# Retention and mixture-of-experts block: state-query products and their sums halved by heads, small steps moved to ScalarE, a new order on every engine

## What was changed

`apply` and `reduce` work on one half of the heads, on 512 columns, and are called four times each for a block. `qs`, their buffer, is now two, one for each block, so that `take_inter` and `apply` of block 1 no longer wait for sums of block 0. `prefix` of block 1 waits for `apply` of its own half. `x_shift` and `x_eps` go from VectorE to ScalarE, as does `x_spread` of block 1 from GpSimd. The lists of all engines are reordered, and the zero products are placed anew: 9 of `warm.0` where 6 were, 7 of `warm.1` where 13 were. The unused sum of heads on TensorE goes.

```diff
-        warm.0 warm.0 warm.0 warm.0 warm.0 warm.0 centre_wk centre_wv project.0.0 centre_wq project_v.0 project.0.1
-        project_v.1 project.1.0 sum_kv prefix.0.0.0 prefix.0.0.1 project.1.1 prefix.0.1.0 centre_wo prefix.0.1.1
-        turn_q prefix.1.0.0 prefix.1.0.1 prefix.1.1.0 turn_ret.0.0 inter project_out.0.0 prefix.1.1.1 turn_ret.0.1
-        warm.1 warm.1 project_out.0.1 warm.1 warm.1 warm.1 warm.1 warm.1 warm.1 warm.1 warm.1 turn_xm.0.0 turn_xm.0.1
-        warm.1 warm.1 warm.1 route.0 turn_ret.1.0 gate.0.0 turn_ret.1.1 up.0.0 up.0.1 gate.0.1 gate.0.2
...
+        warm.0 warm.0 warm.0 warm.0 warm.0 warm.0 warm.0 centre_wk centre_wv project.0.0 centre_wq project_v.0
+        project.0.1 warm.0 project.1.0 warm.0 sum_kv prefix.0.0.0 project.1.1 project_v.1 prefix.0.0.1 prefix.0.1.0
+        prefix.0.1.1 turn_q centre_wo inter prefix.1.0.0 turn_ret.0.0 prefix.1.0.1 project_out.0.0 prefix.1.1.0 warm.1
+        warm.1 turn_ret.0.1 project_out.0.1 prefix.1.1.1 turn_xm.0.0 warm.1 warm.1 warm.1 warm.1 turn_xm.0.1 warm.1
+        route.0 gate.0.0 up.0.0 turn_ret.1.0 turn_ret.1.1 gate.0.1 up.0.1 gate.0.2 up.0.2 project_out.1.0
...
-        rotate_sum.0.0 x_shift.0 x_stats.1 table_dve.0.1 x_eps.0 x_aggr.1 outer_dve.0.0.1 rotate.0.1 x_recip.1
-        rotate_sum.0.1 mask_kv x_eps.1 x_shift.1 apply.0.0 rotate.1.1 reduce.0.0 rotate_sum.1.1 head_var.0.0 apply.0.1
-        head_recip.0.0 reduce.0.1 scale_heads.0.0 head_var.0.1 apply.1.0 head_recip.0.1 scale_heads.0.1 reduce.1.0
-        y_recip.0.0 apply.1.1 y_recip.0.1 first_residual.0.0 first_residual.0.1 reduce.1.1 ln2_recip.0.0 ln2_recip.0.1
-        norm_x1.0.0 norm_x1.0.1 head_var.1.0 head_var.1.1 xm_high_dve.0.0 xm_high_dve.0.1 xm_low.0.0 xm_low.0.1
...
+        x_recip.0 rotate_sum.0.0 x_stats.1 rotate.0.1 x_aggr.1 outer_dve.0.0.1 rotate_sum.0.1 mask_kv x_recip.1
+        apply.0.0.0 rotate.1.1 reduce.0.0.0 apply.0.0.1 rotate_sum.1.1 reduce.0.0.1 apply.0.1.0 head_var.0.0
+        apply.0.1.1 head_recip.0.0 reduce.0.1.0 scale_heads.0.0 reduce.0.1.1 apply.1.0.0 head_var.0.1 reduce.1.0.0
+        head_recip.0.1 apply.1.0.1 scale_heads.0.1 y_recip.0.0 apply.1.1.0 first_residual.0.0 reduce.1.0.1
+        reduce.1.1.0 y_recip.0.1 ln2_recip.0.0 first_residual.0.1 norm_x1.0.0 apply.1.1.1 ln2_recip.0.1
+        xm_high_dve.0.0 norm_x1.0.1 reduce.1.1.1 xm_high_dve.0.1 xm_low.0.0 xm_low.0.1 head_var.1.0 head_var.1.1
...
-        outer_pool.1.0.1 outer_pool.1.1.0 outer_pool.1.1.1 gate_low.0 up_low.0 up_low.1 gate_low.1 hot_weights.0
...
+        outer_pool.1.1.0 gate_low.0 outer_pool.1.1.1 up_low.0 up_low.1 gate_low.1 hot_weights.0 combine.0
...
-        qs = sb("qs", [P, R, D * (DH + 1)])
+        qs = [sb("qs0", [P, R, D * DH]), sb("qs1", [P, R, D * (DH + 1)])]
...
 prefix
-                    pe.wait_ge(sems["qs_done"], r + 1)
+                    pe.wait_ge(*applied(0, r, h))
...
+            def x_shift(b):
...
+                activate(shift[b][:, :], x_mv[b][:, :, 0], Identity, bias=root_eps[:, :], scale=-D ** -0.5
+                         ).then_inc(sems["shift_done"], 1)
...
 take_inter
                 act.wait_ge(sems["inter_ps"], 1)
-                for r in range(R):
-                    act.wait_ge(*summed(0, r))
...
+            def apply(b, r, h):
+
+                for t in range(h + 1):
+                    dve.wait_ge(sems["pre_ps"], upto("pre_ps", b, r * HALVES + t + 1))
+                dve.wait_ge(*rotated(b, QUERIES))
+                of_half = slice(h * HH, (h + 1) * HH)
+                terms = qs[b][:, r, :].rearrange("p (h v u) -> p h v u", h=H, v=DH)
+                tt(terms[:, of_half, :, 0:DH], state[r][:, half(h)].rearrange("p (h v u) -> p h v u", v=DH, u=DH),
+                   heads(qk[b][QUERIES][:, r, :])[:, of_half, :].unsqueeze(2).broadcast_to([P, HH, DH, DH]), ALU.mult
+                   ).then_inc(sems["applied"], 1)
+
+            def reduce(b, r, h):
+
+                dve.wait_ge(*applied(b, r, h))
...
+                cols = slice(h * HH * DH, (h + 1) * HH * DH)
+                terms = qs[b][:, r, :].rearrange("p (n u) -> p n u", n=D)
+                nc.vector.tensor_reduce(result(b, r)[:, cols], terms[:, cols, :], AX, ALU.add).then_inc(sems["summed"], 1)
```

More of the change, by code:

```diff
@@ L40 @@
 KEYS, QUERIES = 0, 1
-SUM_ON_PE = ()
 ROOT_ON_ACT = (("y", 0), ("ln2", 0), ("y2", B - 1))
@@ new lines @@
+        gate.0.7 spread.0.1 up.0.6 up.0.7 spread.0.2 turn_xm.1.0 turn_xm.1.1 down.0.1.1 spread.0.3 gate.0.8 down.0.0.1
+        down.0.1.0 spread.0.4 route.1 spread.0.5 down.0.2.0 down.0.2.1 gate.1.0 down.0.3.0 gate.1.1 up.0.8 spread.0.6
+        down.0.3.1 gate.1.2 down.0.4.1 spread.0.7 down.0.4.0 turn_comb.1 up.1.0 up.1.1 spread.1.0 down.0.5.0
+        down.0.6.0 gate.1.3 spread.1.1 up.1.2 gate.1.4 down.0.5.1 spread.1.2 gate.1.5 down.0.6.1 down.0.7.0 down.0.8.0
+        spread.1.3 down.0.7.1 down.0.8.1 gate.1.6 spread.1.4 down.1.0.1 up.1.3 gate.1.7 down.1.0.0 spread.1.5 up.1.4
@@ L92 @@
+        down.1.1.1 down.1.1.0 spread.1.6 up.1.5 gate.1.8 up.1.6 spread.1.7 down.1.2.1 up.1.7 down.1.3.1 up.1.8
+        down.1.2.0 down.1.3.0 down.1.4.0 down.1.5.0 down.1.6.0 down.1.7.0 down.1.8.0 down.1.4.1 down.1.5.1 down.1.6.1
+        down.1.7.1 down.1.8.1
     """,
     act="""
-        sqrt_table.0 take_w.0 take_w.1 take_v.0.0 take_v.0.1 take_v_ps take_k up_high.0 take_v.1.0 take_wo take_v.1.1
-        gate_high.0 head_square.0.0 head_root.0.0 head_square.0.1 take_qt take_ret.0.0 head_root.0.1 take_inter
@@ L96 @@
[L96 to L100, removed]
@@ L101 @@
-        take_comb.1 take_c.1.0 silu.1.2 take_c.1.1 silu.1.3 take_c.1.2 take_c.1.3 silu.1.4 take_c.1.4 silu.1.5
-        silu.1.6 take_c.1.5 take_c.1.6 silu.1.7 silu.1.8 take_c.1.7 sqrt_table.1 y2_root.1.0 y2_root.1.1
+        sqrt_table.0 take_w.0 take_w.1 take_v.0.0 x_eps.0 take_v_ps x_shift.0 take_v.0.1 x_spread_act.1 take_v.1.0
+        take_k take_v.1.1 gate_high.0 x_shift.1 x_eps.1 up_high.0 head_square.0.0 take_qt head_root.0.0 take_inter
+        head_square.0.1 take_wo take_ret.0.0 head_root.0.1 var_y.0.0 y_root.0.0 take_ret.0.1 var_x1.0.0 var_y.0.1
@@ new lines @@
+        ln2_root.0.0 y_root.0.1 head_square.1.0 gate_high.1 var_x1.0.1 ln2_root.0.1 up_high.1 head_square.1.1
+        head_root.1.0 head_root.1.1 silu_table silu.0.0 take_ret.1.0 tanh.0 take_ret.1.1 softmax.0 silu.0.1 silu.0.2
+        var_y.1.0 silu.0.3 var_y.1.1 silu.0.4 take_comb.0 var_x1.1.0 silu.0.5 var_x1.1.1 take_c.0.0 take_c.0.1
+        silu.0.6 take_c.0.2 xm_high.1.0 xm_high.1.1 take_c.0.3 silu.0.7 take_c.0.4 silu.0.8 take_c.0.5 tanh.1
+        softmax.1 silu.1.0 silu.1.1 take_c.0.6 take_c.0.7 take_comb.1 take_c.1.0 silu.1.2 silu.1.3 take_c.1.1 silu.1.4
@@ L103 @@
+        take_c.1.2 silu.1.5 take_c.1.3 silu.1.6 take_c.1.4 take_c.1.5 silu.1.7 take_c.1.6 take_c.1.7 silu.1.8
+        sqrt_table.1 y2_root.1.0 y2_root.1.1
     """,
     dve="""
-        make_sel x_stats.0 wv_head_sums x_aggr.0 table_dve.0.0 x_spread.0 centre_wv_heads rotate.0.0 x_recip.0
-        rotate_sum.0.0 x_shift.0 x_stats.1 table_dve.0.1 x_eps.0 x_aggr.1 outer_dve.0.0.1 rotate.0.1 x_recip.1
-        rotate_sum.0.1 mask_kv x_eps.1 x_shift.1 apply.0.0 rotate.1.1 reduce.0.0 rotate_sum.1.1 head_var.0.0 apply.0.1
@@ L113 @@
[L113 to L117, removed]
+        make_sel table_dve.0.0 x_stats.0 wv_head_sums x_aggr.0 centre_wv_heads table_dve.0.1 x_spread.0 rotate.0.0
@@ new lines @@
+        xm_high_dve.0.0 norm_x1.0.1 reduce.1.1.1 xm_high_dve.0.1 xm_low.0.0 xm_low.0.1 head_var.1.0 head_var.1.1
+        head_recip.1.0 head_recip.1.1 scale_heads.1.0 logits.0 scale_heads.1.1 best.0 best_index.0 one_hot.0
+        score_gap.0 hidden.0.0 hidden.0.1 hidden.0.2 first_residual.1.0 hidden.0.3 first_residual.1.1 hidden.0.4
+        hidden.0.5 norm_x1.1.0 norm_x1.1.1 xm_low.1.0 xm_low.1.1 hidden.0.6 logits.1 best.1 best_index.1 score_gap.1
+        hidden.0.7 one_hot.1 hidden.0.8 hidden.1.0 hidden.1.1 y2_stats.0.0 y2_stats.0.1 hidden.1.2 hidden.1.3
@@ L118 @@
+        y2_aggr.0.0 hidden.1.4 y2_aggr.0.1 y2_centre.0.0 y2_centre.0.1 hidden.1.5 hidden.1.6 hidden.1.7 hidden.1.8
+        y2_stats.1.0 second_residual.0.0 y2_aggr.1.0 second_residual.0.1 y2_centre.1.0 y2_stats.1.1 y2_recip.1.0
+        y2_aggr.1.1 y2_centre.1.1 y2_recip.1.1 second_residual.1.0 second_residual.1.1
     """,
     pool="""
-        tables make_heads make_ident make_centre pads table_pool.1.0 table_pool.1.1 make_upto outer_pool.0.0.0
-        x_spread_pool.1 outer_pool.0.1.0 outer_pool.0.1.1 rotate_pool rotate_pool_sum outer_pool.1.0.0
@@ L122 @@
-        outer_pool.1.0.1 outer_pool.1.1.0 outer_pool.1.1.1 gate_low.0 up_low.0 up_low.1 gate_low.1 hot_weights.0
-        combine.0 combine_low.0 y_rstd.1.0 y_rstd.1.1 ln2_rstd.1.0 ln2_rstd.1.1 weigh.0.1 weigh.0.2 weigh.0.3
-        weigh.0.4 weigh.0.5 hot_weights.1 combine.1 combine_low.1 weigh.0.6 weigh.0.7 weigh.0.8 weigh.1.1 weigh.1.2
-        weigh.1.3 weigh.1.4 weigh.1.5 y2_rstd.0.0 weigh.1.6 weigh.1.7 weigh.1.8 y2_rstd.0.1
```

(75 more changed lines are left out.)

21 lines of the change are left out of this document (1 added, 20 removed).

## The computation

```python
x = x + _layernorm(_L0_attn_ref(_layernorm(x), WQ, WK, WV, WO, gamma, beta))
x = x + _layernorm(_L0_ffn_ref(_layernorm(x), router_w, router_bias, up_proj, gate_proj, down_proj,
                               sh_gate, sh_up, sh_down))
...
# attention: 16 heads of width 8, 256 positions, width 128
Q, K = xpos_rotate(Q), xpos_rotate(K)
QK = jnp.einsum('bihd,bjhd->bhij', Q, K)
R = jnp.einsum('bhij,bjhd->bihd', QK * D[None], V)     # D[h,i,j] = scale_h ** (i - j) for j <= i
y = group_norm(R.reshape(b, s, d), gamma, beta, h) @ WO
...
# experts: 16 of hidden width 64, the best 2 of each token, and a shared one of width 128
hidden = jax.nn.silu(gate_all) * up_all
out = jnp.einsum('nk,nkd->nd', combine, down_all) + sh_hidden @ sh_down.T
```

## Baseline

| | us |
|---|---|
| time, median of 3 runs (62.52 to 63.15) | 63.0 |
| time of the profiled execution | 62.88 |
| its span, slowest core | 61.0 |
| spans of the 8 cores | 57.6 to 61.0 |
| TensorE busy | 52.1 (85%) |
| VectorE busy | 38.6 (63%) |
| ScalarE busy | 31.6 (52%) |
| GpSimd busy | 37.7 (62%) |

### Profiler output for the unedited kernel

How to read it: one execution, slowest core, us unless ns; L and a number is a source line. 1 busy time by engine, 2 the same in 40 slices (tenths; PEclk the granted TensorE clock), 3 DMA queues, 4 the chain that set the end, 5 groups by cost and what they waited for, 6 DMA issues and landing times.

```text
span 61.0 us, 1153 instructions; the slowest of 8 cores (57.6 to 61.0 us)
## 1 busy us (share of the span) xinstructions
PE 52.1 (85%) x324; PEld 45.7 (75%) x324; DVE 38.6 (63%) x125; ACT 31.6 (52%) x99; POOL 37.7 (62%) x65
## 2 busy tenths in 40 slices
PE   2989999999399999139999999999999999999400
PEld 2978799653242679039999998999999999999300
DVE  0346998959998999999452184638031546095950
ACT  4501141634523988919282598939764557674200
POOL 5895509999999921940006158895867867975000
PEclk9999999999999999995555699999999999999999
DMA  0888989700000000000000000000000000000022
GB/s 0 181 227 201 262 282 293 263 15 0 0 0 0 0 5 11 0 0 5 0 0 0 0 0 0 0 5 11 0 0 0 0 0 0 0 0 11 0 86 86
DMA packets 1158, 2.97 MB, mean 49 GB/s; under 512 B 128, under 2 KB 384, under 8 KB 1152
## 3 DMA queue, kind: packets, MB, share of 16 engines
q1 hardware_dynamic: 1152, 2.89, 16.9%
HBM read 2.63 MB, written 0.26 MB: 47 GB/s over the span
## 4 chain that ended last, share of the span: by engine, by line
PE 58%; DVE 23%; DMA 6%; issue 6%; DVEq 1%; SPq 1%; ACT 0%
PE state L601 7%; DMA second<-in_second 6%; DVE qs L874 5%; PE state L533 4%; PE state L534 4%; PE state L535 4%; PE state L590 3%; PE bank_v L601 3%; DVE ret_sb L888 3%; PE state L466 3%; PE bank_q L533 2%; PE bank_m L601 2%; PE bank_q L535 2%; PE bank_q L534 2%; PE bank_v L456 2%
## 5 line engine op out<-in xcount | busy, mean ns | idle before, releaser
L742 ACT ACTIVATE cbc<-state 128x256 f32<-128x256 f32 x16 | 6.1, 383 | 5.6 <-PE state L590 5.6
L767 POOL TENSOR_TENSOR kv<-qk,v 128x512 f32<-128x512 f32 x7 | 7.3, 1065 | 2.2 <-ACT v L639 2.2
L466 PE MATMUL state<-kv,upto_now 128*128 128x512 f32 x16 | 7.7, 593 | 0.0
L1147 POOL TENSOR_TENSOR hid<-part,cbc 128x256 f32<-128x256 f32 x8 | 5.8, 732 | 1.8 <-DVE part L983 0.9
L1147 POOL TENSOR_TENSOR part<-sil,cbc 128x256 f32<-128x256 f32 x8 | 5.8, 733 | 1.6 <-ACT cbc L742 1.0
L533 PE MATMUL state<-xm_hi,w_up 128*128 128x256 f32 x18 | 6.3, 347 | 0.0
L983 DVE TENSOR_TENSOR hid<-state,part 128x256 f32<-128x256 f32 x8 | 3.2, 421 | 4.7 <-PE state L535 3.0
L601 PE MATMUL state<-w_down,hid 128*128 128x128 f32 x36 | 5.8, 278 | 0.0
L534 PE MATMUL state<-xm_hi,w_up 128*128 128x256 f32 x18 | 5.4, 302 | 0.0
L590 PE MATMUL state<-comb_t,sel 128*128 128x256 f32 x16 | 5.4, 337 | 0.0
L535 PE MATMUL state<-xm_lo,w_up 128*128 128x256 f32 x18 | 5.3, 297 | 0.0
(11 more groups left out here) (191 smaller groups left out, 162.2 us busy)
## 6 DMA issues: line engine op xcount, KB each, us to landing
g_in<-in_gates SPq DMA_DIRECT2D x1, 584.0 KB, 8.0
u_in<-in_ups SPq DMA_DIRECT2D x1, 576.0 KB, 9.0
w_down<-in_downs SPq DMA_DIRECT2D x1, 576.0 KB, 9.9
third<-in_third SPq DMA_DIRECT2D x1, 320.0 KB, 5.6
second<-in_second SPq DMA_DIRECT2D x1, 257.0 KB, 3.9
first<-in_first SPq DMA_DIRECT2D x1, 256.0 KB, 2.8
result<-x SPq DMA_DIRECT2D x2, 128.0 KB, 1.7
```

Source lines behind the costliest of these rows:

```text
L466: mm(state[r][:, half(h)], upto_now[:, :], kv[b][r][h][:, :], start=True, stop=True).then_inc(sems["pre_ps"], 1)
L767: return engine.tensor_tensor(kv[b][r][h][:, :].rearrange("p (h v u) -> p h v u", v=DH, u=DH), k.unsqueeze(2).broadcast_to([P, HH, DH, DH] ...
L1147: tt(dst[:, :], other[:, :], cbc[n - 1][:, :], ALU.mult).then_inc(weight_used(b, n)[0], 1)
```

## Timing with the edit

The edit saved 7.3% of the run time.

| | before | after |
|---|---|---|
| time, median of 4 runs each, us | 62.83 (62.52 to 63.15) | 58.33 (58.03 to 59.55) |
| ratio to before, 95% interval | 1 | 0.927 (0.911 to 0.942) |
| profiled execution: time, span of slowest core, us | 62.88, 61.0 | 58.10, 56.2 |
| spans of the 8 cores, us | 57.6 to 61.0 | 55.5 to 56.2 |
| TensorE, VectorE, ScalarE, GpSimd busy, us | 52.1, 38.6, 31.6, 37.7 | 48.1, 37.4, 32.5, 37.5 |

What follows compares the result with a forecast made beforehand. VectorE was taken to bound the kernel up to the transpose of the normed tokens, TensorE from there; 1.2 - 0.6 + 0.7 + 0.3 = 1.6 us gave 61.4 us, and with the clock's chance 61.3 us, range 58.3 to 62.7.

Steps and rivals of the forecast that it cites:

- The clock: Half clock for about four and a half slices behind the TensorE gap: expected to stay; one in four it goes, about 58.4 us.
- an earlier first product: VectorE's first product of state and query starts earlier, with small steps dropped and one prefix half needed: 1.2 us gained.
- the rest: Stretch ahead of the transpose: halving costs 0.6 us, the last sum gains 0.7 us, shorter waits gain 0.3 us.
- The cost of halving: Fixed time of splitting 1024 columns into 512: about 0.07 us for each of 8 splits, 0.6 us back.
- the last sum behind the second norm: The last sum, 1.35 us, stood ahead of the second norm; half and more now comes behind it, 0.7 us gained.
- shorter waits: Waits that were for whole products were to give some 0.3 us.
- packed behind the transpose: TensorE packed from the transpose of the normed tokens to the end, so a microsecond gained before is one at the end.
- The way to the other side: Last prefix half waits behind a GpSimd weight pass, clock falls earlier and longer: 63.8 us; 0.08 for slower by over 1%.

## Afterwards

### Why the prediction was wrong

It forecast 61.3 us, in 58.3 to 62.7; it was 58.33 us. The direction was right, the gain over twice the one forecast. The main cause of the gain is two things of about the same size: TensorE kept its full clock in the expert part (from the router's first product to the last down product; 2.6 us), and the router started 2.7 us earlier. Of these 5.3 us, 0.6 was lost again, as the expert part itself is longer in the new kernel.

**The clock: the step that failed.** The prediction said that the new list has fewer zero products ahead of the transpose, so the drop to half clock would stay in the slowest core, and gave it one chance in four that it went. It counted zero products where it should have laid them out in time. The old kernel had 13, ten of them where TensorE was nearly busy, and then nothing for 2.3 us. The new one has 7, one block of them inside the wait between the two transposes, and a prefix product and a projection moved closer to it. Runs showed both directions. The old kernel with nine more zero products in its gap, and nothing else changed, took 60.38 us against 63.0. The new kernel without its seven took 60.16 us, and every core fell to half. And a kernel with whole products and sixteen zero products, but a gap of 1.26 us between the two transposes, fell in five cores of eight. That the new kernel keeps its clock is not sure in every execution either: in one of four, 59.55 us, one core had a mean clock of 0.970. The Trainium skill, "TensorE: Matmul & The Clock Gate", section "What's actually happening", says that the gate sets the clock by how busy TensorE has been recently, and that it watches on a free-running beat. By that rule, the trace agrees: in the old kernel cores with the same 2.3 us gap came out both ways, about 7 us at half in one and none in another (core 2, 61.0 us of span, and core 4, 57.7).

**The earlier router: right mechanism, too small.** The forecast was 1.2 us for an earlier first product and 0.4 us net from the rest. Measured, as means of 8 cores: the first product 12.51 to 10.64 us, 1.87 us; the rest from there to the router 14.89 to 14.10 us, 0.79 us. The term mis-sized was the first. The prediction counted small steps, one of them at 0.65 us, and left out the query's table, which moved into VectorE's wait for the third load: 0.41 us in six cores of the old kernel, 1.29 us in cores 4 and 5, beside a GpSimd outer product. Four small steps and table took 1.5 to 2.2 us of rows in each core. With them put back alone the new kernel took 59.38 us, 1.05 us more, and the first product came 1.2 us later. Without the three added early zero products it came 0.3 us later, and the kernel's time stayed (58.35 us). What is left, some 0.4 us, would lie in the prefix half and TensorE's early order; that is not shown.

**The stretch.** The cost of halving agrees with the forecast 0.07 us for each split: starts are 1.13 us apart for 1024 columns and 0.60 us for 512. It does not follow from the two durations that the prediction took it from, 0.69 and 1.23 us, which would give 0.15. What the prediction missed is a collision: in the old kernel the two norms ahead of the transposes took 1.23 to 1.37 us together on all eight cores, beside a GpSimd pass over the weights, in the new one 0.34 us each, before that pass begins. Moved away alone, in the old kernel with its gap filled, the pass let the norms take 0.60 us, and the stretch from the first product to the router's inputs fell from 14.91 to 14.32 us. That is 0.6 of the 0.79 us, which leaves 0.2 for the three terms that were forecast at 0.4 together (halving, the last sum behind the second norm, shorter waits); none of the three was tried by itself. The moved pass then stretched another VectorE step from 0.50 to 1.53 us, and the time stayed (60.57 against 60.38 us). So the norms gain in the new order, and the old order gets nothing of it by that move.

**What halving gives.** Not settled. Whole products in the new order took 66.08 us at the least, with prefix halves in a row and sixteen zero products 63.96 us, but both are slower in the stretch than the old kernel, which has whole products as well, and in both the clock fell. Old order, whole products, small steps moved, the pass moved and the gap filled gave 60.09 us. In its four cores whose early products ran at full speed the router's inputs were 0.9 to 1.6 us behind the new kernel. Halving, its list and the two buffers share that; no run shows which of them has how much.

**A term that was not in the sum.** The prediction took TensorE to be packed behind the transpose, so that a microsecond gained ahead of it is one at the end. The expert part takes 26.9 us in the new kernel and 26.3 us in the old one at full clock: of the 5.4 us of span gained (2.8 and 2.6), 0.6 go there. The new list of expert products alone does not explain it. The same list took 26.6 us in every core when small steps and table were back on VectorE and the router started 1.1 us later; all of these 0.3 us lie in its first 3.2 us, ahead of the output projection of block 1. And the old list took 26.96 us in every core of the kernel with small steps and pass moved, where the router started 0.8 us earlier than with the gap filled alone; there TensorE waited 0.42 us for block 1's normed result. In these runs part of an earlier router was lost right behind it. What the list itself costs wasn't tried.

**The way to the other side** was a fall of the clock earlier and for longer, 63.8 us. It did not come. The last prefix half did stand behind a GpSimd pass, but VectorE did not wait for it: the outer product ended at 20.66 us in core 0, and VectorE came to its product at 22.77 us. The fall of the clock was nearer: without the seven zero products it came between 23.5 and 25.5 us in every core, and cost 1.8 us.

### What to carry to other kernels

Draw TensorE's work and gaps in time around every wait, and put filler inside the wait that starves it; a count of filler products says nothing (7 kept the clock here, 13 and 16 in other places did not). Try that fill alone first: here one line of the list was worth 2.6 of 4.5 us. A two-column VectorE step that lasts 0.6 us in the trace isn't small: look at what GpSimd runs at that moment, and check where the collision goes when you move one side. An earlier start is not an earlier end: measure the part behind it too (26.3 us of it became 26.6 to 27.2).

### What the runs showed of the hardware that was not expected

Some VectorE steps wait out a GpSimd step. A 128x2 `tensor_tensor` took 0.13 to 0.15 us alone and 0.45 to 1.03 us beside GpSimd; a 128x256 one 0.41 and up to 1.29 us; a pair of 128x128 `tensor_scalar` steps 0.60 and 1.23 to 1.37 us; a pair of 128x128 products of two SBUF tensors 0.50 and 1.53 us. `tensor_reduce` on 1152 columns took 1.34 us with GpSimd idle (core 2, old kernel with gap filled and pass moved) and 1.34 to 1.35 us beside its pass (core 2, old kernel). The Trainium skill, "SBUF — State Buffer", section "Who interferes with whom", says that a VectorE instruction with two SBUF inputs, or in a two-port mode, contends with GpSimd and that whichever is first holds the port for its whole instruction, while `tensor_reduce` never does. By that rule, the trace agrees in each of these rows.

The clock fell in all cores around gaps of 0.93, 0.91 and 0.86 us with one transpose between each, in two cores already in the second gap, and held with 0.93 and 0.58 us and five zero products between them. With a gap of 1.25 to 1.28 us and zero products on both sides it fell in five cores and held in three; with 2.3 us, in six and two. Early in the kernel, 128x128 fp32 products ran at half speed up to 10 us in some cores (four took 1.06 us against 0.61 to 0.68) while the granted clock's row read 1.00, and which cores did so changed: cores 2 and 4 of the new kernel with six early zero products, cores 0, 3, 4 and 6 of the old one with its gap filled and its pass and small steps moved.
